# Counting edges in three streams, and taking the product with the means beside the gather

**Profiler page.** How to read it: one execution, slowest core, us unless ns; L and a number is a source line. 1 busy time by engine, 2 the same in 40 slices (tenths; PEclk the granted TensorE clock), 3 DMA queues, 4 the chain that set the end, 5 groups by cost and what they waited for, 6 DMA issues and landing times.

```text
span 2697.3 us, 74513 instructions
## 1 busy us (share of the span) xinstructions
PE 2326.3 (86%) x24960; PEld 1893.2 (70%) x24961; DVE 1700.1 (63%) x3776; ACT 1241.5 (46%) x1872; POOL 1544.4 (57%) x1583
## 2 busy tenths in 40 slices
PE   6898888888888888899999868888889888889876
PEld 5888888787878784445455437777778777778764
DVE  8898878888888786632222345565556655566543
ACT  4444444444444441113344555555555555555545
POOL 7777777777777770010000037777777777777720
PEclk9999999999999998999999969999999999999998
DMA  5554445454545446867666424444444444444411
GB/s 164 167 180 164 169 157 175 163 170 163 168 163 170 165 161 200 223 181 195 170 192 162 133 86 130 131 132 129 131 131 131 135 131 131 130 132 132 131 46 48
DMA packets 189450, 402.60 MB, mean 149 GB/s; under 512 B 43762, under 2 KB 88696, under 8 KB 189084
## 3 DMA queue, kind: packets, MB, share of 16 engines
q1 hardware_dynamic: 117548, 235.45, 27.2%
q0 software_dynamic: 62784, 154.40, 20.7%
q10 hardware_dynamic: 8752, 8.47, 1.0%
HBM read 267.85 MB, written 130.32 MB: 148 GB/s over the span
## 4 chain that ended last, share of the span: by engine, by line
POOL 43%; PE 28%; issue 18%; DVE 4%; DMA 3%; ACT 3%; DVEq 1%; POOLq 0%; ACTq 0%
POOL rows_a L502 23%; POOL rows L523 20%; PE ps L807 15%; PE ps L702 2%; DMA rows_a<-in_x,src_i 2%; PE ps L907 2%; PE ps L885 2%; PE ps L896 2%; PE ps L708 1%; DMA rows<-p_d,src_i 1%; PE ps L830 1%; PE ps L915 1%; ACT row L659 1%; DVE pre L1293 1%; PE ps L793 1%
## 5 line engine op out<-in xcount | busy, mean ns | idle before, releaser
L523 POOL DMA_INDIRECT rows<-p_d,src_i x784 | 760.2, 970 | 659.4 <-DMA p_d<-p_sb 420.6
L502 POOL DMA_INDIRECT rows_a<-in_x,src_i x783 | 771.9, 986 | 243.7 <-issue 231.7
L702 PE MATMUL ps<-low_hot,z 128*128 128x128 bf16 x10179 | 659.9, 224 | 20.0 <-DVE acc L1094 10.5
L702 PEld LDWEIGHTS ps<-low_hot,z 128*128 128x128 bf16 x10179 | 599.9, 100 | 21.8 <-issue 11.5
L547 ACT ACTIVATE block_sb<-ps 128x1536 f16<-128x1536 f32 x261 | 378.8, 1451 | 474.7 <-PE ps L702 464.6
L1067 DVE TENSOR_SCALAR z<-iota_s,place 128x1664 bf16<-128x1664 int16 x783 | 521.6, 719 | 0.0
L807 PE MATMUL ps<-counts,m_parts 128*128 128x512 f16 (+3 forms) x2340 | 437.9, 345 | 4.7 <-DMA m_parts<-m_d,first_ix 4.7
L907 PE MATMUL ps<-W_sb,hid 128*128 128x128 f32 x3136 | 388.2, 278 | 0.0
L907 PEld LDWEIGHTS ps<-W_sb,hid 128*128 128x128 f32 x3136 | 372.0, 195 | 0.0
L807 PEld LDWEIGHTS ps<-counts,m_parts 128*128 128x128 bf16 (+1 forms) x2340 | 215.4, 99 | 213.6 <-issue 14.7
L1293 DVE TENSOR_TENSOR pre<-ps,rows 128x1024 f32<-128x1024 f32 x196 | 240.0, 1224 | 172.6 <-DMA rows<-p_d,src_i 104.0
(11 more groups left out here) (150 smaller groups left out, 2113.1 us busy)
## 6 DMA issues: line engine op xcount, KB each, us to landing
counts_d<-block_sb SPq DMA_DIRECT2D x261, 416.0 KB
counts<-counts_d SPq DMA_DIRECT2D x147, 416.0 KB, 3.8
ea<-in_edge_t SPq DMA_DIRECT2D x196, 128.0 KB, 2.5
counts<-counts_d SPq DMA_DIRECT2D x49, 320.0 KB, 3.3
rows<-p_d,src_i POOLq DMA_INDIRECT x784
rows_a<-in_x,src_i POOLq DMA_INDIRECT x783
p_d<-p_sb SPq DMA_DIRECT2D x49, 128.0 KB, 3.3
m_d<-m_parts ACTq DMA_DIRECT2D x49, 96.0 KB, 4.0
```

Of the source, the lines that this page charges most:

```text
L502: pool.indirect_dma_start(rows_a[n % RA][:, c % KA, :], None, x, bass.IndirectOffsetOnAxis(src_i[:, c:c + 1].bitcast(U32), 0))\
L523: pool.indirect_dma_start(rows[g % RING][:, c % K, :], None, p_d, bass.IndirectOffsetOnAxis(src_i[:, c:c + 1].bitcast(U32), 0))\
L702: last = pe.matmul(to, z_j[:, k, c * P:(c + 1) * P], low_j[:, k, :], start=(k == 0), stop=(k == KA - 1))
```

**Timings so far.**

| | before |
|---|---|
| time, median of 3 | 2698.97 us (2698.34 to 2701.37) |
| the profiled execution | 2699.77 us, span 2697.3 us |
| mean granted TensorE clock | 0.951 |
| TensorE busy | 2326.3 us (86%) |
| TensorE weight loads (beside it) | 1893.2 us (70%) |
| VectorE busy | 1700.1 us (63%) |
| ScalarE busy | 1241.5 us (46%) |
| GpSimd busy | 1544.4 us (57%) |
| DMA from 60 to 1225 us | engines busy 0.54, 173 GB/s |
| DMA from 1225 to 1560 us | engines busy 0.61, 166 GB/s |
| one count block stored | 416 KB, 261 times |
| gathers of the first layer (L502) | 783, 771.9 us busy and 243.7 us idle before them |
| gathers of the second layer (L523) | 784, mean 970 ns, the first at 1588.44 us |

**Reference program.**

```python
# layer 0 (hypergraph convolution), nodes = src, hyperedges = dst
xw = x @ W                                             # 128 x 128
m = segment_sum(xw[src], dst) / degree(dst)            # mean per dst
out = segment_sum(m[dst], src) / degree(src) + b       # back to src
x1 = layernorm(x + softmax(out))
# layer 1 (message passing), 64 edge features, 256 hidden
h = relu(concat(x1[src], edge_attr) @ W1 + b1)
msg = relu(h @ W2 + b2)
y = x1 + segment_sum(msg, dst)
u = relu(layernorm(y) * gamma + beta) @ Wu + bu
result = layernorm(x1 + u)
```

**Modification.** The edges are cut into three streams, each a third of the sorted list, and a group takes one chunk of 128 edges from each. Each chunk gets its own sums and its own block of counts (13 `dst` rows wide, 117x696 in PSUM layout, six matmuls of 117x116 instead of a share of 13 that accumulate over three chunks); eviction goes in halves of 348 columns. The table of counts becomes finished in steps of 128 rows per stream, and the product with the means of finished rows is taken in units of 512 sources, one tile of 128 rows by three parts after each chunk, inside the gather loop; VectorE adds each unit from PSUM into `out_t`. The last block of eight tiles is multiplied after the loop, with the softmax and layer norm in batches of four node tiles beside it. Inputs that do not meet the assumptions about windows take a slow path guarded by a flag. The second layer is unchanged. The loops of the first layer are unrolled.

```diff
+NA = -(-EDGES // (KA * P))
+CA = NA * KA
+WS = 13
+NJ = 9
+TW = 116
+TPP = 6
+JW = TPP * TW
+ZC = WS * NJ
+STRIDE = 16 * P
+KS = NA // 16 + 1
+SB = 9
+UW = 512
+UNITS = -(-SRC // UW)
+RC = 3
...
+def steps_of(u):
+    return [0] if u == 0 else [2 * u - 1, 2 * u]
...
+def ready_step(k):
+    return min(16 * (k + 1) + SLACK, NA)
+def means_slot(k):
+    return ready_step(k) + (4 if k == KS - 1 else 2)
+def firsts_of(u):
+    return [] if u < 2 else [6, 7] if u == SB - 1 else [u - 2]
+def tiles_of(u):
+    return KA * len(steps_of(u)) + len(firsts_of(u))
...
+def opens(u):
+    at = KA * (means_slot(steps_of(u)[-1]) + 4)
+    return at if u == 0 else max(at, opens(u - 1) + UNITS * tiles_of(u - 1))
+OPENS = [opens(u) for u in range(SB)]
+LAST_OPEN = OPENS[-1]
+SLOTS = -(-LAST_OPEN // KA)
...
-            def block_of(z_j, low_j, to, c):
-                for k in range(KA):
-                    last = pe.matmul(to, z_j[:, k, c * P:(c + 1) * P], low_j[:, k, :], start=(k == 0), stop=(k == KA - 1))
-                return last
...
+            def block_halves(q):
+                n, k = divmod(q, KA)
+                if k == 0:
+                    pe.wait_ge(a_z, n + 1)
+                for h in range(2):
+                    i = 2 * q + h
+                    if i >= 3:
+                        pe.wait_ge(a_ev, i - 2)
+                    for c in range(h * TPP // 2, (h + 1) * TPP // 2):
+                        at = (c - h * TPP // 2) * TW
+                        last = pe.matmul(ps[0:ZC, i % 3, at:at + TW], z[n % RZ][:, k, c * ZC:(c + 1) * ZC], low_hot[n % RH][:, k, :],
+                                         start=True, stop=True)
+                    last.then_inc(a_full, 1)
+            def sums(n, k):
+                j, r, bank = n % RA, n % 4, 4 + n % 2
+                if k == 0:
+                    pe.wait_ge(a_got[j], (n // RA + 1) * 16 * KA)
+                    pe.wait_ge(a_hot, n + 1)
+                    if n >= 2:
+                        pe.wait_ge(a_added, n - 1)
+                last = pe.matmul(ps[:, bank, k * WS:(k + 1) * WS], rows_a[j][:, k, :], hot[r][:, k, :], start=True, stop=True)
+                if k == KA - 1:
+                    last = pe.matmul(ps[:, bank, 64:64 + KA * WS], ones_b[:, :], hot_b[r][:, :, :].rearrange("p k w -> p (k w)"),
+                                     start=True, stop=True)
+                    if n % 3 == 2:
+                        for m in range(n - 2, n + 1):
+                            for c in range(KA):
+                                last = pe.matmul(ps[0:TW, bank, P:P + HI], low_hot[m % RH][:, c, :], tile_hot[m % RH][:, c, :],
+                                                 start=(m == n - 2 and c == 0), stop=(m == n and c == KA - 1))
+                    last.then_inc(a_sum, 1)
...
+            def tile_part(u, q, r):
+                i = u * UNITS + q
+                at, to = unit_cols(q)
+                if r == 0:
+                    pe.wait_ge(p_in[i % RC], loaded(i))
+                    if i >= 2:
+                        pe.wait_ge(p_free, i - 1)
+                    if q == 0:
+                        pe.wait_ge(w_parts, steps_of(u)[-1] + 1)
+                f = r - KA * len(steps_of(u))
+                if f == 0 and q == 0:
+                    pe.wait_ge(w_first, 16 * (firsts_of(u)[-1] + 1))
+                rows_n = first_rows(firsts_of(u)[f]) if f >= 0 else P
+                for part in range(3):
+                    last = pe.matmul(ps[:, 6 + i % 2, 0:to - at], m_parts[0:rows_n, u % 2, r, part, :], cnt[0:rows_n, i % RC, r, 0:to - at],
+                                     start=(r == 0 and part == 0), stop=(r == tiles_of(u) - 1 and part == 2))
+                if r == tiles_of(u) - 1:
+                    last.then_inc(p_done, 1)
+            for c in range(LAST_OPEN):
+                n, k = divmod(c, KA)
+                if k == 0:
+                    for step in range(KS):
+                        if n == means_slot(step):
+                            step_means(step)
+                if c < CA:
+                    block_halves(c)
+                if 0 <= n - 1 < NA:
+                    sums(n - 1, k)
+                tile = tile_at(c)
+                if tile is not None:
+                    tile_part(*tile)
...
+            for b in range(NB + 4):
+                if b < UNITS:
+                    for r in range(tiles_of(SB - 1)):
+                        tile_part(SB - 1, b, r)
+                if 0 <= b - 1 < NB:
+                    logits_t(b - 1)
+                if 0 <= b - 3 < NB:
+                    x1_tiles(b - 3)
+                if 0 <= b - 4 < NB:
+                    p_tiles(b - 4)
...
-            def block_part(t):
-                h = t.slot(2)
-                act.wait_ge(a_full, after(t.n))
-                act.wait_ge(block_out[t.slot(3)], t.turn(3) * 32)
-                act.activation(block_sb[t.slot(3)][:, 0:ZA], banks(3 * h, 3), ACT.Copy).then_inc(a_ev1, 1)
-            def block_end(t):
-                act.wait_ge(a_block, after(t.n))
-                act.wait_ge(a_sum, after(t.n - 1))
-                act.activation(block_sb[t.slot(3)][:, ZA:ZW], ps[:, 6, 0:P], ACT.Copy).then_inc(a_ev2, 1)
-            groups_a(act, 0, ((0, block_part), (0, block_end)))
...
+            def block_halves(q):
+                n, k = divmod(q, KA)
+                if k == 0 and n >= 3:
+                    for s in range(KA):
+                        act.wait_ge(block_out[s], 16 * (n - 2))
+                    act.wait_ge(firsts_out[n % 3], 16 * (n // 3))
+                for h in range(2):
+                    i = 2 * q + h
+                    act.wait_ge(a_full, i + 1)
+                    act.activation(block_sb[n % 3][0:ZC, k, h * HALF:(h + 1) * HALF], ps[0:ZC, i % 3, 0:HALF], ACT.Copy)\
+                       .then_inc(a_ev, 1)
...
+            def block_rows(n):
+                for k in range(KA):
+                    q = n * KA + k
+                    sp.wait_ge(a_ev, 2 * q + 2)
+                    if n > 0:
+                        sp.wait_ge(block_out[k], 16 * n)
+                    row = sp.value_load(row_i[0:1, q:q + 1], min_val=1, max_val=KA * ROWS - WS)
+                    row = nc.s_assert_within(row * NJ, 0, (KA * ROWS - WS + 1) * NJ, skip_runtime_bounds_check_because=IN_RANGE)
+                    sp.dma_start(counts_d[bass.ds(row, ZB), :], block_sb[n % 3][0:ZB, k, :]).then_inc(block_out[k], 16)
+                at = (CA if n == 0 else n * KA) * NJ
+                sp.dma_start(firsts_d[at:at + KA * NJ, :].rearrange("(k j) c -> j k c", j=NJ), block_sb[n % 3][ZB:ZC, :, :])\
+                  .then_inc(firsts_out[n % 3], 16)
+            def unit_rows(i):
+                u, q = divmod(i, UNITS)
+                at, to = unit_cols(q)
+                if i >= RC:
+                    sp.wait_ge(p_done, i - RC + 1)
+                if q == 0:
+                    for s in range(KA):
+                        sp.wait_ge(block_out[s], 16 * ready_step(steps_of(u)[-1]))
+                    for h in range(3):
+                        sp.wait_ge(firsts_out[h], 16 * ((ready_step(steps_of(u)[-1]) + 2 - h) // 3))
+                for h, k in enumerate(steps_of(u)):
+                    of = count_rows.rearrange("(s r) c -> s r c", s=KA)[:, k * P:(k + 1) * P, at:to].rearrange("s p c -> p s c")
+                    sp.dma_start(cnt[:, i % RC, KA * h:KA * h + KA, 0:to - at], of).then_inc(p_in[i % RC], 16)
+                for h, a in enumerate(firsts_of(u)):
+                    sp.dma_start(cnt[0:first_rows(a), i % RC, KA * len(steps_of(u)) + h, 0:to - at],
+                                 first_counts[a * FT:a * FT + first_rows(a), at:to]).then_inc(p_in[i % RC], 16)
...
+            def add_unit(i):
+                u, q = divmod(i, UNITS)
+                at, to = unit_cols(q)
+                dve.wait_ge(p_done, i + 1)
+                got = ps[:, 6 + i % 2, 0:to - at]
+                if u == 0:
+                    dve.tensor_copy(out_t[:, at:to], got).then_inc(p_free, 1)
+                else:
+                    dve.tensor_tensor(out_t[:, at:to], out_t[:, at:to], got, ALU.add).then_inc(p_free, 1)
```

More of the change, by code:

```diff
@@ L75, with block_of_step, first_rows, tile_at @@
 LOADS_W = 12
[L76 to L91, removed]
+assert IT * RING == NG and STEPS * TS == T and NA * KA == CA and PA * QA == CA and NG <= PG * 2 and NA % 3 == 0
+assert SRC >= NODES + 1 and HI * TW == SRC and KS == 2 * SB - 1 and FLAST <= P and 2 * STRIDE + TOP >= NODES + WS
+def steps_of(u):
+    return [0] if u == 0 else [2 * u - 1, 2 * u]
+def block_of_step(k):
+    return (k + 1) // 2
+def ready_step(k):
[6 more added lines that the diff above has]
+    return KA * len(steps_of(u)) + len(firsts_of(u))
+def first_rows(a):
+    return FLAST if a == 7 else FT
+def opens(u):
[4 more added lines that the diff above has]
+SLOTS = -(-LAST_OPEN // KA)
+def tile_at(c):
+    for u in range(SB - 1):
+        i = c - OPENS[u]
+        if 0 <= i < UNITS * tiles_of(u):
```

(295 more changed lines are left out.)

952 lines of the change are left out of this document (405 added, 547 removed).

**Estimate beforehand.** The prediction took GpSimd's gathers, then the serial means product, to bound the first layer. Gather stage 1100 us, 190 us behind it and 1109 us unchanged from the second layer's first gather gave 2399 us, predicted as 2400 us, range 2310 to 2490.

**After the run.** Change in run time: +6.7%.

The kernel became slower: 2877.57 us in the median (2872.52 to 2887.71) against 2698.65 us measured beside it, a ratio of 1.0667 with a 95% interval of 1.0633 to 1.0700. The profiled execution spans 2885.9 us.

What follows compares the result with a forecast made beforehand.

Steps and rivals of the forecast that it cites:

- what bounded the kernel before: First layer: GpSimd paces the gather stage, about 3.9 us a group, 261 groups about 1016 us; then the means product is the chain.
- each eviction of 348 columns: ScalarE in the gather loop: six half evictions a group, an estimated 0.45 us each, 2.7 us a group, which fits.
- the pace of the gather stage: First-layer gather loop: 4.15 us a group with throttling and waits, so the stage ends near 1100 us.
- Transfers: Gather loop: about 1.05 MB a group; short rows at 190 GB/s give 5.5 us, about 2750 us; chance of slower 0.04.
- the 4.0 us of the sum: TensorE per group: count matmuls about 1.1 us, sums and degrees near 1.1 us, means product about 1.75 us.
- the start: First layer: the gather stage, at 4.15 us a group, was to end near 1100 us instead of 1020.
- what follows: Behind the gather: 39 us of seventh-block tiles, about 122 us for thirteen units with node tiles, some 30 us drain: 190 us.

**Why the prediction was wrong.**

The prediction was 2400 us, 300 us faster, by this sum: the stage of gathers ends at 1100 us, 190 us of product and node work follow, then the 1109 us of the second layer, which the change leaves alone. Measured were 2877.57 us.

**Right: what bounded the kernel before.** The gather paced its stage at 3.9 us a group and the serial product followed. (By the rows a group took 3.86 us and 261 of them 1008 us, 8 us less than was written; the sum does not use it.) The second layer took 1104.7 us from its first gather, where 1109 us were forecast, and each eviction of 348 columns 461 ns where 0.45 us was estimated. In proportion to 1451 ns for 1536 columns it would have been 0.33 us, so the estimate held by a fixed part that its working did not show.

**Wrong, and the main cause: the pace of the gather stage.** The prediction set 4.15 us for a group of three chunks, from the gather (3.9 us), TensorE (4.0 us) and ScalarE (2.7 us), and weighed transfers as the risk. It left out SyncE, whose instructions it put at nothing, and SyncE set the pace. Each 128-edge chunk now has a block of counts of its own, stored at a row that depends on the data, so SyncE does, per group, three register loads (613 ns each), shifts and checks (0.2 us), and DMA issues (334 ns) with small gaps between them, some 1.4 to 1.6 us a store, where it did one such sequence for three chunks before. With the small store and the loads of the units of counts this fills 5.43 us a group; 0.37 us more it waits, mostly for earlier stores to land, and the pace is 5.80 us instead of 4.15 us. ScalarE then waits for its buffers (from 300 to 1500 us 318.0 us for the small stores alone), TensorE for ScalarE (288.3 us before weight loads), and the gather for TensorE (243.8 us in its largest row). Shown both ways: with constant rows in place of the loaded ones, so that the counts land beside their place, and the same transfers, the loop took 4.51 us a group and the kernel 2549.7 us, 328 us less and under the 2699 us of the kernel before the change; with each row loaded twice it took 7.23 us a group and 3259.6 us. The Trainium skill, "DMA: Bandwidth & Descriptors", section "Latency and other measured facts", gives about 600 ns as the floor of such a load. The median of 613 ns lies there, but as a floor it does not hold in these traces, and the measurement decides: the shortest of these loads took 427 ns, and where each was made twice, the second took 275 ns in the median.

**Transfers: the stated risk, but not the cause.** The prediction's way to a slower kernel was that short rows lower the rate of DMA from 272 to 190 GB/s, 5.5 us a group and 2750 us. (It called this half; 190 is 0.70 of 272.) The pace came out near that number by another mechanism, so the nearness is luck: the DMA engines were 63% busy at 178 GB/s, and moved 231 GB/s as soon as SyncE had less to do. The bytes were counted right: 1.05 MB in 5.80 us are 181 GB/s. Only with the loads gone did landings matter: SyncE waited 359 of 800 us for earlier stores of the same stream, and the loop stopped at 4.51 us instead of 4.15 us. A fourth buffer did not move it (2551.1 us). TensorE was busy 88% of that loop, 3.97 us a group, close to the 4.0 us of the sum. Whether the rest of the excess comes from the load on the DMA engines, from the order that the stores keep or from TensorE was not separated.

**TensorE's clock followed.** It fell from 0.951 to 0.878 over the span and to 0.79 in the loop, where TensorE stood waiting again and again; with the loads gone it was 0.92 in the same stretch, with them doubled 0.69. As both runs changed SyncE's instructions alone, the lower clock is a consequence of the waits, not their start.

**Too low: the start.** The 1100 us forecast as the end of the gather stage are 261 groups of 4.15 us, 1083 us, and 17 us before them. The first block store starts at 67.3 us (32.6 us before the change). SyncE first issues eight fills of tables with zeros (three before the change), and the chain of waits goes through the landing of one of them. The issues, and then the chain:

```profile
3.53 11.80 SPq L463 DMA_DIRECT2D counts_d<-zeros_b  x3
15.38 10.90 SPq L463 DMA_DIRECT2D firsts_d<-zeros_b  x1
...
33.58 12.51 SPq L463 DMA_DIRECT2D counts_d<-zeros_b  x3
46.13 10.75 SPq L496 DMA_DIRECT2D m_d<-zeros_b  x1
```

```profile
37.24 28.92 DMA counts_d<-zeros_b
66.22 0.56 SPq L510
```

ScalarE stands for 33.5 us, until 80.8 us, for a buffer after its third group. No run took the fills away alone, so this share rests on the trace.

**Slightly low: what follows.** 190 us were forecast behind the stage. From the last block store (1568.6 us) to the first gather of the second layer (1781.2 us) it was 213 us. 29 us of it are one store of the inverse degrees, a transposing write that SyncE waits for before it loads the next counts, here in the chain:

```profile
1598.61 29.36 DMA inv_d<-acc_h
1628.41 0.54 SPq L401
1629.99 2.62 SPq L529
1633.71 4.62 DMA cnt<-firsts_d
```

The miss in the first gather of the second layer (1781 us against 1100 + 190 = 1290 us) adds up so: the stores take 1501 us from first to last instead of 1083 (418 us), they begin at 67 us instead of 17 (50 us), and what follows takes 213 us instead of 190 (23 us), 491 us in all. The loop is by far the largest part. With constant rows the stores took 1165 us from first to last, so 336 of its 418 us went with the register loads, and 82 us stay whose cause is open.

**What to carry to other kernels.**

Price the engine that issues the DMAs like any other: a store whose address comes from the data costs its queue 1.4 to 1.6 us here, and splitting one such store into three triples that, even if the bytes are few. A low share of DMA with an engine that waits for stores to land calls for a look at when the stores were issued, not only at how long they take. A change that uses slack under one paced engine has to list every queue that gets more instructions per step, the one without compute among them.

**What was not expected of the hardware.**

The same register load takes different times on different queues: before the change its median was 596 ns on SyncE and 302 ns on TensorE's queue, from 500 to 700 us:

```profile
L289 PEldq TENSOR_LOAD <-meta_a x53: 297/302/694, 500.9 to 699.3; - x53
L289 DVEq TENSOR_LOAD <-meta_a x53: 301/306/812, 501.1 to 699.5; - x53
L289 SPq TENSOR_LOAD <-meta_a x53: 428/596/982, 501.1 to 699.5; - x53
```

Of two loads in a row on SyncE the first took 608 ns in the median and the second 275 ns; with its shifts and check (0.17 us) and the gaps between them the second added 0.48 us. Why it is shorter was not tried. And a fill of a DRAM table with zeros holds the queue that issues it: 12.51 us for three fills of `counts_d` with 128 rows each, 10.90 us for a fill of only three rows of `firsts_d` right behind others, where a block store of 108 rows took 0.33 us to issue. The three are not alike: the first took 0.61 us, the second 2.97 us and the third 8.84 us. What the later ones and the small fill wait for was not tried.
